# GpSimd splits the next batch's row maxima ahead of the parts of the projection three batches on

## The diff under test

In GpSimd's step the call that splits the maxima of batch p+1 moves in front of the call that splits the queries and keys of batch p+3. Nothing else differs.

```diff
                     do(-3, "dispatch")
                 if before > 1:
                     do(-2, "tally")
+                if left:
+                    do(1, "split_max")
                 if left >= AHEAD:
                     do(AHEAD, "split_qk")
-                if left:
-                    do(1, "split_max")
                 if left >= AHEAD:
                     do(AHEAD, "keep_xn")
                 if before:
```

## What the kernel has to compute

```python
x = x + _L0_attn_a_ref(_layernorm(x, axis=-1), ...)   # gated linear attention
x = x + _L0_ffn_ref(_layernorm(x, axis=-1), ...)      # an attention of its own, then routed experts ("f1")
x = x + _L0_attn_b_ref(_layernorm(x, axis=-1), ...)   # causal attention with a position bias ("b")
x = x + _L0_ffn_ref(_layernorm(x, axis=-1), ...)      # the same layer again ("f2")

# attention in both: 16 heads of 8 columns, 256 tokens, 16 batches
scores = jnp.einsum('bhqd,bhkd->bhqk', q, k) / math.sqrt(D)   # "b" adds bias and a causal mask
probs = jax.nn.softmax(scores, axis=-1)
out = jnp.einsum('bhqk,bhkd->bhqd', probs, v)
```

## Where the time went without the edit

| | |
|---|---|
| time, median of 3 runs | 1938.79 us (1935.13 to 1940.0) |
| the profiled execution, own time | 1943.8 us |
| its span | 1941.9 us |
| granted TensorE clock, mean of the span | 0.823 |
| TensorE busy | 1583.4 us (82%) |
| VectorE busy | 1124.9 us (58%) |
| ScalarE busy | 713.9 us (37%) |
| GpSimd busy | 578.5 us (30%) |
| chain that ended last, by engine | PE 44%, DVE 11%, issue 7%, SPq 3%, DMA 3%, POOL 2% |

### Profiler output for the unedited kernel

The page is one execution under the profiler, slowest core; times in us unless marked ns, Lnnn a source line. Parts: engine busy times, 40 slices in busy tenths (PEclk is TensorE's granted clock), DMA queues, the critical chain, the costliest instruction groups (busy, mean ns, idle before and its releaser), DMA issues.

```text
span 1941.9 us, 40698 instructions
## 1 busy us (share of the span) xinstructions
PE 1583.4 (82%) x12340; PEld 1020.1 (53%) x12341; DVE 1124.9 (58%) x3020; ACT 713.9 (37%) x1476; POOL 578.5 (30%) x1059
## 2 busy tenths in 40 slices
PE   3889888988745888888589589999998887887498
PEld 2777777777632444444357345555544444443276
DVE  2665656566626778775224355556666777775243
ACT  0111111111103655555234024444445555656143
POOL 1000101010023455552224322222223455543244
PEclk9677676767656989897689669999989988989599
DMA  6000000000014334331122343333343333340122
GB/s 193 1 0 0 0 0 0 0 0 0 1 43 96 76 90 96 82 90 38 36 79 80 100 88 74 82 81 74 83 85 86 89 83 84 91 95 21 60 76 56
DMA packets 125180, 116.80 MB, mean 60 GB/s; under 512 B 17255, under 2 KB 107885, under 8 KB 125028
## 3 DMA queue, kind: packets, MB, share of 16 engines
q1 hardware_dynamic: 119396, 102.28, 22.9%
q0 software_dynamic: 5632, 12.63, 1.9%
HBM read 61.06 MB, written 53.65 MB: 59 GB/s over the span
## 4 chain that ended last, share of the span: by engine, by line
PE 44%; DVE 11%; issue 7%; SPq 3%; DMA 3%; POOL 2%; ACT 1%; DVEq 0%; POOLq 0%; ACTq 0%
PE ps L1294 5%; PE ps L1600 4%; PE ps L1614 3%; PE ps L1298 3%; PE ps L1243 3%; PE ps L1238 3%; PE ps L1314 3%; DVE g_e L713 2%; PE ps L1211 2%; DVE a_nm L713 2%; PE ps L1328 2%; PE ps L1605 2%; PE ps L1250 2%; PE ps L1245 1%; PE ps L1212 1%
## 5 line engine op out<-in xcount | busy, mean ns | idle before, releaser
L1118 ACT ACTIVATE a_P<-ps 128x512 f32<-128x512 f32 (+1 forms) x384 | 215.4, 565 | 268.2 <-PE ps L1265 145.7
L713 DVE TENSOR_REDUCE a_nm<-ps 128x2 f32<-128x512 f32 x256 | 168.8, 682 | 77.5 <-PE ps L1250 73.2
L717 DVE TENSOR_REDUCE g_e<-ps 128x3 f32<-128x384 f32 x256 | 138.3, 555 | 121.9 <-PE ps L1253 120.2
L713 DVE TENSOR_REDUCE g_e<-ps 128x2 f32<-128x512 f32 x256 | 168.7, 682 | 55.7 <-PE ps L1250 54.5
L1243 PE MATMUL ps<-a_ks,a_qs 54*128 54x256 bf16 x384 | 108.4, 298 | 76.8 <-DVE a_nm L713 38.4
L919 POOL TENSOR_SCALAR a_ve<-a_mv 128x2 f32<-128x2 f32 x112 | 24.6, 219 | 385.8 <-DVE a_mv L658 380.3
L1243 PEld LDWEIGHTS ps<-a_ks,a_qs 54*128 54x128 bf16 x384 | 35.7, 95 | 159.0 <-DVE a_nm L713 67.5
L1258 PE MATMUL ps<-a_qs,a_ks 57*128 57x256 bf16 x384 | 108.6, 294 | 2.4 <-ACT a_P L1118 1.2
L1250 PE MATMUL ps<-a_ks,a_qs 54*128 54x256 bf16 x384 | 108.1, 297 | 0.0
L414 POOL TENSOR_SCALAR g_sv<-g_ss 128x8 f32<-128x8 f32 x16 | 3.1, 197 | 351.4 <-DVE g_ss L346 351.4
L1265 PE MATMUL ps<-a_qs,a_ks 57*128 57x256 bf16 x384 | 107.2, 290 | 0.0
(11 more groups left out here) (326 smaller groups left out, 5030.3 us busy)
## 6 DMA issues: line engine op xcount, KB each, us to landing
qk_parts<-a_pt SPq DMA_DIRECT2D x192, 96.0 KB, 2.3
qk_parts<-a_pt SPq DMA_DIRECT2D x288, 64.0 KB, 2.1
a_qs<-qk_parts SPq DMA_DIRECT2D x72, 192.0 KB, 3.8
a_ks<-qk_parts SPq DMA_DIRECT2D x72, 192.0 KB, 4.4
g_A<-row_sorted SPq DMA_DIRECT2D x40, 128.5 KB
g_B<-row_sorted SPq DMA_DIRECT2D x40, 128.5 KB
g_wc<-qk_parts SPq DMA_DIRECT2D x24, 192.0 KB, 3.7
g_cw<-qk_parts SPq DMA_DIRECT2D x24, 192.0 KB, 4.2
```

The source lines that it names most:

```text
L713: nc.vector.tensor_reduce(a_nms[r % 2].rearrange("p (t h) -> p t h", t=TB)[:, :, slot(h)], ps[h % 2][:].rearrange("p (t c) -> p t c", t=TB ...
L717: nc.vector.tensor_reduce(a_m3s[r % 2][:, 3 * slot(h):3 * slot(h) + 3], ps[h % 2][:, 0:CAUSAL].rearrange("p (t c) -> p t c", c=P), AXX, AL ...
L1118: nc.scalar.activation(a_P[h % NP][:, 0:W], ps[2 + h % 2][:, 0:W], ACT.Exp).then_inc(S["PT"].sem, 1)
```

## Measured

The kernel now needs 7.0% more time.

The changed kernel takes 2073.65 us (median of 4 runs, 2070.14 to 2075.82) against 1937.94 us of before in the same comparison: 1.0696 times as long, 95% interval 1.0677 to 1.0715. The span of the profiled execution grew from 1941.9 to 2068.3 us, by 126.4 us. The forecast was slower, with the right cause in the steps of b, and too small: 2073.65 us lies above its range of 1955 to 2030 us.

What follows compares the result with a forecast made beforehand. TensorE was taken to carry most of the chain ending last, VectorE behind it; 32 us in b plus 34 us in feed-forward steps made 66 us, less a few for absorbed waits: 2000 us, range 1955 to 2030 us.

Steps and rivals of the forecast that it cites:

- the right cause in the steps of b: In b, the projection's split waits for the last of 16 maxima; its first cast moves 4.6 us later, maxima's transfers about 2.5 us.
- a loop of maxima, queue and next scores: Maxima, SyncE's queue and the next step's first scores form a loop, so the delay of about 2.5 us returns each step.
- 13 by 2.5 us, 32 us: Some 13 attention steps of b each lose 2.5 us through the later maxima's transfers, 32 us in all.
- The delay was a little short: In b, the queue's last parts end near 1326.7 instead of 1322.1, and the maxima's transfers leave about 2.5 us after 1324.18.
- the stall would absorb a few waits: A few us come off the 66 us sum for waits behind VectorE that the stall absorbs.
- 1.3 us (34 us in 26): In 26 feed-forward steps routing holds GpSimd first, so half the delay is taken: about 1.3 us a step, 34 us.
- The rival of the forecast: Queue has more slack, TensorE's 11.9 us of waits for split maxima fall away; near 1928 us; faster by over 0.3%: 0.07.

## Review

### Why the prediction was wrong in size and right in sign

**Main cause.** GpSimd now splits the maxima first, so the projection's split waits with it for the last of the 16 maxima. Its ten parts enter SyncE's in-order queue 4.7 us later (in the steps compared, the first is issued 2.53 us after that maximum instead of 2.14 us before it), and in the attention b the maxima's transfers behind them land after TensorE is ready for the next step. With GpSimd's order left as it was and only the first part held back in SyncE's queue, the kernel took 2074.63 us; the change takes 2073.65 us. In the feed-forward steps of the changed kernel a second effect stands in front of the queue: GpSimd's copy of the normed rows comes after the split and holds VectorE about 0.6 us a step (6.8 us in 11 waits of f2).

**The direction was right, and in b the loop.** The forecast said that the delay goes round a loop of maxima, queue and next scores and returns in every step. In the chain of b that ended last in the changed kernel that loop is the step: 24.5 us from one split of the maxima to the next. In the feed-forward steps it mostly is not: TensorE waited for these transfers 5 times in twelve steps of f1 and 2 times in twelve of f2.

**The steps of b: forecast 13 by 2.5 us, 32 us; measured 67.5 us in sixteen.** The count was three short: b and f2 are one chain, and in b's last three steps the parts of f2's first batches go out. In the first twelve steps the loss was 4.5 us a step, in two parts. The delay was a little short: from the end of the maxima to the next step's first scores it is 12.65 us (1404.21 to 1416.86) where it was 9.54 us before (1317.56 to 1327.10), 3.1 us more; the forecast took its queue from a step without a slow issue (6.7 us for the ten parts), and here one part took 1.21 us instead of about 0.6 (7.2 us; 6.6 to 8.3 us over the steps). And a term was missing: behind the wait TensorE ran 3.7 us at a granted clock of 0.54, in the very stretch that leads to the next maxima. With the wait filled by useless matmuls that clock stayed up (0.99 instead of 0.91 over twelve steps) and the b step fell from 24.93 to 23.33 us, 1.6 us. The sentence that the stall would absorb a few waits, and that something comes off the sum, had it the wrong way round: the stall added to the work behind it.

**A feed-forward step: forecast 1.3 us (34 us in 26), measured 2.4 us in f1 and 2.6 us in f2 (60.7 us in twenty-four).** The forecast took half of the delay in b, an estimate with no row of such a step behind it, and put it on the queue alone. The step that failed is the assumption that the queue is the only thing that the late split delays. In one step of f2 the maxima's transfers did leave 3.55 us later, but TensorE seldom waited for them. GpSimd has the copy of the normed rows next in its order, and VectorE's next norm overwrites those rows. With the maxima's transfers sent after four of the ten parts, the feed-forward steps stayed 2 us longer under the new GpSimd order than under the old; with two buffers for the rows as well, the whole fell from 2021.53 to 1985.69 us, level with the old order under the same queue (1990.1 us, one run). With the two buffers alone only 8 us came back (2065.69 us); the late transfers then held TensorE for 13.5 us in f2 instead of 5.8 us.

**How much of the feed-forward loss is the clock stays open.** In f2, 20.3 of the 31.7 us lost in twelve steps are matmuls that run longer; one such step has a stretch of 10 us at a granted clock of 0.50, where a step of before had 3.5 us at 0.51. But filling TensorE's idle time there brought the clock up and no time back (2072.33 us). That the queue was then the next limit, or that the added matmuls took the gain themselves, is not shown.

**The other side.** The rival of the forecast, 11.9 us of TensorE's waits for the split maxima falling away, did come about: 0.7 us are left. No gain is seen from it. In b it could bring none: the transposed maxima are ready to be sent 6.6 us after the last maximum in both kernels. In the feed-forward steps what it brought was not measured by itself.

The Trainium skill, "TensorE: Matmul & The Clock Gate", section "HAM oscillation — how this bites in real kernels", describes loops like the one in b: where the matmuls wait for a DMA each time round, they restart at the slow clock each time. The trace agrees in b: 0.54 behind the wait in one step, and 1.6 us a step less with the waits filled.

The Trainium skill's "DMA: Bandwidth & Descriptors", section "Issuing engines are not separate DMA queues", calls the issuing sequencer's time for a transfer "usually small relative to the DMA itself". For one part the rows agree in part, about 0.6 us of issue against 2.1 to 2.3 us from issue to landing. For ten in a row the measurement decides: they hold the queue for 6.7 us in a step of before and 7.2 us in one of after, while the maxima's transfer lands 2.02 us after its own issue, so in b it is mostly issue time that the loop pays.

### What to carry to other kernels

Before an operation is moved ahead on an engine that runs in program order, list all that now stands behind its wait, and follow each to the queue or engine it feeds: here no gain of the early piece was seen, and both pieces behind it, the parts and the copy, became limits. A transfer that the next step waits for stands badly behind ten issues of 0.6 us for a batch three steps on; but the other order must be timed as well: with GpSimd's old order, sending the maxima after four of the ten parts cost 52 us (1990.1 us in one run, against 1938.04 us), as the stacked parts then came last. When a forecast puts TensorE to wait once in each step, add the clock's price behind the wait from rows at the lower level.

### What was not expected

In one feed-forward step of the changed kernel TensorE was busy 4.15 of 6.12 us, and its idle gap at the end of them was 0.97 us; the granted clock, 1.00 in that stretch, then fell to 0.50 and stayed there for 10 us of nearly full work (9.64 us busy). A delay of VectorE by 0.65 us stood in a step some 2.5 us longer than those of before. And the two limits of such a step, the copy of the normed rows and the maxima's late transfers, hid each other: with the maxima sent ahead of most parts in the queue, two buffers for the normed rows brought 36 us (2021.53 to 1985.69), with the queue as it was 8 us.
